# A token mixer on eight cores: state-space numerator to VectorE, a new order of the mixer's slots, and GpSimd's low weights placed behind the sine multiply

## The chip, the cores and the metric

One Trainium2 chip, all eight cores, each with the same program on a share of the batch: 4 of 32 sequences a core, no traffic between cores. A core has TensorE (PE), VectorE (DVE), ScalarE (ACT), GpSimd (POOL) and SyncE (SP), which issues the DMAs. The time is the device time of the slowest core in microseconds (us), median of several runs.

## The reference

Three parts, each added to the stream h (H = 128 rows of L = 1024 for each sequence):

```python
# 1 state-space kernel: x gives C, params give A, B, dt
Cc = Bc * C * (exp(dtA) - 1.0) / A
h = 2.0 * einsum('chn,hnl->chl', Cc, exp(dtA * ell)).real
# 2 token mixer on layernorm(h), 4 layers on a stream of width 128
y = silu(layernorm(s, l1w, l1b))
y = sconv(y, pr + 1j * pi, lr + 1j * li)        # complex decay along the rows
s = s + y * scl
y = layernorm(s, l2w, l2b)
s = s + W2 @ silu(W1 @ y + b1_) + b2_
h = h + Wout @ layernorm(s) + bout
# 3 base linear layer plus top-2 of 8 low-rank experts on layernorm(h)
h = h + base(x) + sum_of_two_experts(x)
```

All in float32. The large products of parts 2 (Wout) and 3 are done in three passes with a rounded high part and a remainder ("low weights") of each operand: high x high, low x high, high x low.

## The kernel before

**Front (0 to 40 us).** `par` holds the parameters. VectorE computes exp(dt) and lam by series (lines 725 to 789), ending in `turns`; ScalarE makes the magnitudes (29 exponentials, lines 525 to 530) and then scaled copies of the turns (lines 535 to 543), VectorE subtracts whole turns (`tab_d`, `far_d`, `turn_n`), ScalarE takes sines and cosines. The weights of the sum need a numerator (`nu_re`, `nu_im`, `mod`: seven 128x128 operations on GpSimd, lines 386 to 394, with two squares on ScalarE, lines 518 and 520, which stand ahead of the exponentials) and a reciprocal `inv2` on VectorE (lines 810 and 811).

**Table batches (40 to 90 us).** Sixteen batches of 8 heads: VectorE multiplies tables (`much_d`, `fine_d`), TensorE takes the product, ScalarE evicts it to `kt`. VectorE may be three batches ahead (`DB = 3`).

**Token mixer (98 to 171 us).** 16 pairs of a sequence and a layer (k = 0 to 15; sequence k % 4, layer k // 4) go through a pipeline of four stages; `slots` runs t = 0 to 18 and in slot t pair t is in stage 0, pair t-1 in stage 1, t-2 in stage 2, t-3 in stage 3. Each engine has its own order of work in a slot, written by hand, and semaphores between them:

- stage 0, first norm: VectorE `statistics`, `aggregate` (variance in `mv`), `ve` = variance + epsilon (line 981), GpSimd `rs` = ve to the power -1/2 (line 488), VectorE `xn` (line 959), TensorE transpose (line 1290), ScalarE `act_s` (silu, line 677).
- stage 1, decay: VectorE `uc` = act_s x cosine (line 976), GpSimd `us` = act_s x sine (line 484), VectorE two scans (lines 987, 991), cosine multiply (995) and sine multiply (999), TensorE adds both to the stream in PSUM (lines 1331, 1336).
- stage 2, second norm: like stage 0, with `zb` on ScalarE (line 669) at its end.
- stage 3, MLP: TensorE W1 x zb (line 1300), ScalarE four `hid` (line 657), TensorE b2 (line 1305, a product with one row of ones) and W2 x hid (line 1308). A float32 product is two passes on TensorE.

In the same slots ScalarE rounds the high weights (`wbh`, line 646) and GpSimd computes the low ones: `wbl` in 16 chunks of 128x580 (`rest_chunk`, line 470), one in each slot from t = 2 on, at the end of its slot; `wol` and `lbl` in quarters (`rest`, line 460), in slots 0 to 2, 17 and 18.

**Tail of the mixer.** Sequences 0 and 1 leave the pipeline in slot 16: `front_statistics` (line 1023), `front_norm` (`xz`), transposes, `zf`, `zh`, and `zl` (line 1041), then Wout (`front_wout`), `kt` update, and the split `xh`, `xl` (line 1070), for which the experts' matmuls wait.

**Final stage (170 to 239 us).** Line 1373 and its neighbours: for each sequence the base layer and experts on TensorE.

Of the kernel before, what the change touches and what calls it, by code (L numbers as in the profile page):

```python
# [16 lines left out]
P = 128  # L17
# [119 lines left out]
def build_program(nc, x1, x2, params, vecs_in, bin_in, win_t, w1_t, w2_t, b2_in, wout_t, wcat_t, bbase_in,  # L137
                  lora_b, out):
    with ExitStack() as ctx:
# [3 lines left out]
        def held(stack, name, shape, dt=F32):  # L143
# [16 lines left out]
        b2 = held(ctx, "b2", [1, NL, D])  # L160
# [6 lines left out]
        ones = held(ctx, "ones", [1, P])  # L167
# [102 lines left out]
        s_clamp, s_ea, s_low, s_nident, s_parts, s_joined, s_turned, s_whole, s_rem, s_rest_dt = (  # L270
            sem("k_" + n) for n in ("clamp", "ea", "low", "nident", "parts", "joined", "turned", "whole", "rem", "rest_dt"))
# [80 lines left out]
        def _(pool):  # L352
# [3 lines left out]
            g.memset(ones[:], 1.0)  # L356
# [153 lines left out]
        def _(act):  # L510
# [137 lines left out]
            def slot(t, stage):  # L648
                k = stage[3]
# [65 lines left out]
        def _(dve):  # L715
# [81 lines left out]

            dve.wait_ge(s_const, 2)
# [10 lines left out]
            dve.wait_ge(s_numer, 1)  # L809
            step(ts(inv2, mod, 0.5, None, ALU.mult))  # L810
            step(v.reciprocal(inv2, inv2))
# [150 lines left out]
            def slot(t, stage):  # L962
                norms = [(stage[q], q // 2) for q in (0, 2) if stage[q] is not None]
                k = stage[1]
                for n in norms:

                    if n[1] or t == 0 or t >= C:
                        statistics(*n)
                for n in norms:
                    aggregate(*n)  # L970
# [6 lines left out]
                w = normed(stage)  # L977
                if w is not None:
                    for k_, w_ in norms:
                        dve.wait_ge(t_mv[w_], k_ + 1)  # L980
                    ts(ve[:, t % 2, w], mv[:, t % 2, w, 1], EPS, None, ALU.add).then_inc(t_ve, 1)
# [176 lines left out]
        def _(pe):  # L1158
# [144 lines left out]
            def unhidden(k):  # L1303
                c, lay, u = seqs[k]
                mm(psum[:, STREAM[c], 0:D], ones[:], b2[:, lay], start=False, stop=False, skip_group_check=True)  # L1305
                for f in range(FC):
# [3 lines left out]
                ins.then_inc(t_w2, 1)  # L1310

            def slot(t, stage):
                k = stage[3]
                if k is not None:
                    hidden(k)
# [5 lines left out]
                    unhidden(k)  # L1321
                k = stage[1]
                if k is not None:
# [10 lines left out]
                if k is not None:  # L1334
                    pe.wait_ge(t_ms, k + 1)
                    mm(psum[:, STREAM[c], 0:D], scan_s[:, u], ident[:], start=False, stop=True, skip_group_check=True).then_inc(t_conv, 1)
# [166 lines left out]
```

## Time and profile before

| | |
|---|---|
| three runs | 241.98, 241.39, 241.91 us (median 241.91) |
| the profiled run | 241.35 us, span 239.6 us on the slowest core |
| spans of the eight cores | 238.4 to 239.6 us |
| busy share of the span | PE 87%, DVE 84%, ACT 54%, POOL 36% |
| first table batch on VectorE | starts at 40.33 us |
| first token statistics | start at 98.92 us |
| uc of slots 3, 4, 5, 15 and 16 | start at 109.71, 114.61, 117.97, 153.37 and 156.91 us |
| first experts' matmul | starts at 170.42 us |

The page was taken on the slowest core in one profiled execution. A row of the timeline gives the start and duration of an instruction, or of several alike in a row (x2), whose durations overlap; "idle before" is the engine's wait and what ended it. The chain is what the end hangs on, followed back link by link.

### The profile page before, as it was taken

The page shows a single profiled execution, that of the slowest core. Times are in us where ns is not written, and L with a number is a line of the kernel's source. Part 1 is how long each engine was busy: PE and PEld are TensorE (multiplying, and loading weights), DVE is VectorE, ACT ScalarE, POOL GpSimd, SP SyncE. Part 2 cuts the span into 40 slices and gives each one's busy share as a digit, 9 for nine tenths or more (in the row PEclk, how much of TensorE's full clock was granted, in tenths as well). Part 3 has the DMA queues.
Part 4 walks back from the last instruction along what each step waited for, and adds up shares of the span by engine and source line. Part 5 has one row for each costly group of instructions (what it writes and reads, how often), then busy time and mean ns, then how long its engine had stood idle before and what let it go on. Part 6 is the DMA issues. An engine that isn't in the chain of part 4 may idle for free.

```text
span 239.6 us, 4440 instructions; the slowest of 8 cores (238.4 to 239.6 us)
## 1 busy us (share of the span) xinstructions
PE 208.4 (87%) x1566; PEld 177.9 (74%) x1566; DVE 201.1 (84%) x526; ACT 129.3 (54%) x324; POOL 85.5 (36%) x131
## 2 busy tenths in 40 slices
PE   0469995898989899778999999978999999999991
PEld 0443574798989897336877877867899999899891
DVE  4977999999999997899989988983879976776852
ACT  3989997599384757345767767746252210301000
POOL 3889000000000001368778878868041040230400
PEclk9999999599999999999999999999999999999999
DMA  4999980000000000000000000000000200202002
GB/s 106 306 319 315 306 306 1 0 3 0 3 0 3 3 1 4 0 0 0 3 0 1 3 0 0 4 1 0 0 3 0 88 3 0 89 3 88 0 0 88
DMA packets 5719, 12.27 MB, mean 51 GB/s; under 512 B 577, under 2 KB 3521, under 8 KB 5186
## 3 DMA queue, kind: packets, MB, share of 16 engines
q1 hardware_dynamic: 5698, 12.00, 15.6%
q8 instruction: 12, 0.20, 0.3%
q14 instruction: 9, 0.07, 0.1%
HBM read 9.90 MB, written 2.10 MB: 50 GB/s over the span
## 4 chain that ended last, share of the span: by engine, by line
PE 50%; DVE 35%; ACT 7%; issue 5%; DMA 1%; POOL 0%; DVEq 0%
PE psum L1373 6%; PE psum L1375 6%; PE psum L1374 6%; PE psum L1308 6%; PE psum L1300 6%; DVE much_d L308 5%; DVE fine_d L311 5%; PE psum L1237 3%; ACT zb L669 3%; PE psum L1253 3%; PE psum L1305 2%; PE psum L1238 2%; DVE res L889 2%; DVE tab_d L837 2%; DVE far_d L837 2%
## 5 line engine op out<-in xcount | busy, mean ns | idle before, releaser
L1237 PE MATMUL psum<-much_d,fine_d 128*64 128x64 f32 x256 | 32.9, 232 | 3.0 <-DVE much_d L868 3.0
L1373 PE MATMUL psum<-wbh,xh 128*128 128x324 f32 (+1 forms) x96 | 33.4, 348 | 0.0
L1375 PE MATMUL psum<-wbh,xl 128*128 128x324 f32 (+1 forms) x96 | 32.5, 338 | 0.0
L1374 PE MATMUL psum<-wbl,xh 128*128 128x324 f32 (+1 forms) x96 | 32.5, 338 | 0.0
L1238 PE MATMUL psum<-much_d,fine_d 128*64 128x64 f32 x256 | 32.3, 229 | 0.0
L1237 PEld LDWEIGHTS psum<-much_d,fine_d 128*64 128x64 f32 x256 | 26.5, 145 | 4.5 <-DVE much_d L868 3.8
L444 POOL TENSOR_TENSOR rsk<-rsk,powers 128x3 f32<-128x3 f32 (+1 forms) x2 | 1.4, 715 | 72.9 <-DVE rsk L882 72.9
L622 ACT ACTIVATE kt<-psum 64x256 f32<-64x256 f32 (+1 forms) x32 | 18.9, 592 | 15.6 <-PE psum L1238 15.4
L1238 PEld LDWEIGHTS psum<-much_d,fine_d 128*64 128x64 f32 x256 | 26.6, 146 | 0.0
L470 POOL TENSOR_TENSOR wbl<-wraw,wbh 128x580 fp32r<-128x580 f32 x16 | 24.8, 1550 | 0.0
L657 ACT ACTIVATE hid<-psum,vecs 128x128 f32<-128x128 f32 x64 | 18.2, 368 | 7.5 <-PE psum L1300 7.5
L1300 PE MATMUL psum<-zb,w 128*128 128x128 f32 x128 | 18.4, 287 | 3.5 <-ACT zb L669 3.5
L1169 PE MATMUL psum<-wraw,over_l 128*128 128x512 f32 (+1 forms) x48 | 19.1, 547 | 2.0 <-DMA wraw<-wcat_t 2.0
L308 DVE TENSOR_TENSOR much_d<-xw,far_d 128x512 f32<-128x512 f32 x32 | 20.6, 684 | 0.1
L1300 PEld LDWEIGHTS psum<-zb,w 128*128 128x128 f32 x128 | 15.5, 191 | 6.9 <-ACT zb L669 6.9
L311 DVE TENSOR_TENSOR fine_d<-tab_d 128x512 f32<-128x512 f32 x32 | 20.6, 684 | 0.0
L1375 PEld LDWEIGHTS psum<-wbh,xl 128*128 128x128 f32 x96 | 18.0, 188 | 1.5
L1373 PEld LDWEIGHTS psum<-wbh,xh 128*128 128x128 f32 x96 | 18.1, 189 | 1.3
L1374 PEld LDWEIGHTS psum<-wbl,xh 128*128 128x128 f32 x96 | 18.1, 188 | 1.3
L1308 PE MATMUL psum<-w,hid 128*128 128x128 f32 x128 | 18.5, 288 | 0.0
L1308 PEld LDWEIGHTS psum<-w,hid 128*128 128x128 f32 x128 | 15.5, 191 | 1.9
L505 POOL TENSOR_TENSOR rso<-rso,powers 128x1 f32<-128x1 f32 x4 | 2.6, 647 | 39.5 <-DVE rso L1094 39.5
(249 smaller groups left out, 517.7 us busy)
## 6 DMA issues: line engine op xcount, KB each, us to landing
wraw<-wcat_t SPq DMA_DIRECT2D x4, 1160.0 KB, 15.1
w<-w_t SPq DMA_DIRECT2D x2, 1024.0 KB
out<-h SPq DMA_DIRECT2D x8, 162.0 KB, 3.7
out<-h SPq DMA_DIRECT2D x4, 188.0 KB, 2.4
winm<-win_t SPq DMA_DIRECT2D x1, 512.0 KB, 6.9
woraw<-wout_t SPq DMA_DIRECT2D x1, 512.0 KB, 13.1
lbraw<-lora_b SPq DMA_DIRECT2D x1, 512.0 KB, 13.5
bbase<-bbase_in SPq DMA_DIRECT2D x1, 512.0 KB, 14.2
```

Source lines behind the costliest of these rows:

```text
L308: yield tt(dst.rearrange("p h (a c) -> p h a c", c=C), xw[:, part, t, :].unsqueeze(2).broadcast_to(wide_x), far[:, part, :, t].rearrange(" ...
L311: yield tt(dst.rearrange("p h (b a) -> p h b a", a=8), near[:, part, 0, t].unsqueeze(2).broadcast_to(wide_p), near[:, 1 - part, 1, t].unsq ...
L470: tt(wbl[:, k, n], wraw[:, k, n], wbh[:, k, n].bitcast(F32), ALU.subtract).then_inc(w_lo, 1)
L622: ins = a(dst, src, ACT.Copy)
L1169: ins = mm(psum[:, bank, 0:cols_.stop - cols_.start], over_l[:], wraw[:, k, cols_], start=(k == 0), stop=(k == A - 1))
L1237: mm(o, fine_d[:, s % DB, 0, h], much, start=True, stop=False)
L1238: ins = mm(o, fine_d[:, s % DB, 1, h], much, start=False, stop=True)
L1300: mm(psum[:, bank, at:at + H], w1[:, lay, f * P:(f + 1) * P], zb[:, u], start=True, stop=True).then_inc(t_w1, 1)
L1308: ins = mm(psum[:, STREAM[c], 0:D], hid[:, u, f], w2[:, lay, f], start=False, stop=(f == FC - 1), skip_group_check=True)
L1373: mm(dst, xh[:, u, k, :], wbh[:, k, o:o + n], start=(k == 0), stop=False)
L1374: mm(dst, xh[:, u, k, :], wbl[:, k, o:o + n], start=False, stop=False)
L1375: return mm(dst, xl[:, u, k, :], wbh[:, k, o:o + n], start=False, stop=(bank == 4 and k == A - 1))
```

## The change

1. Front: the seven numerator operations go from GpSimd to VectorE, behind `base_t`; ScalarE's two squares go behind the exponentials; VectorE's scaling and reciprocal of `mod` go ahead of the wait for the last scaled copies.
2. Slots: `ve` goes from VectorE to ScalarE, at the start of its slot; VectorE takes stage 2 ahead of stage 0 in statistics; on TensorE b2 is a product over 128 rows (the first column of the identity, repeated), issued ahead of W2; W2 is cut in two pieces of two blocks, of which the second stands behind the transpose of stage 2; the sine scan goes ahead of that transpose.
3. GpSimd's chunks of `wbl`: none in slots 2 and 3, then one in each slot from 4 to 16, behind a wait for VectorE's sine multiply (`t_ms`); two in slot 17; the last one and the quarters of `lbl` wait for `zl`.

```diff
 def quarters_in(t):
-    return {0: [0], 1: [1, 2], 2: [3], LAST_PAIR0 + 1: [4, 5], LAST_PAIR0 + 2: [6, 7]}.get(t, [])
+    return {0: [0], 1: [1, 2], 2: [3]}.get(t, [])
+def chunks_in(t):
+    return {LAST_PAIR0 + 1: [13, 14]}.get(t, [t - 4] if 4 <= t <= LAST_PAIR0 else [])
...
-        b2 = held(ctx, "b2", [1, NL, D])
+        b2 = held(ctx, "b2", [P, NL, D])
...
-                if t > 0:
-                    for i in leading_in(t - 1):
-                        if i >= 2:
-                            rest_chunk(i - 2)
+                if t >= 4 and k is not None:
+                    pool.wait_ge(t_ms, k + 1)
+                for i in chunks_in(t):
+                    rest_chunk(i)
             slots(slot)
+            pool.wait_ge(f_zl, 1)
+            rest_chunk(15)
+            for i in range(4, 8):
+                rest(i)
             front_rstd(1)
...
+                w = normed(stage)
+                if w is not None:
+                    for k, w_ in [(stage[q], q // 2) for q in (0, 2) if stage[q] is not None]:
+                        act.wait_ge(t_mv[w_], k + 1)
+                    wait(act, t_rs, t - 1)
+                    a(ve[:, t % 2, w], mv[:, t % 2, w, 1], ACT.Copy, bias=EPS).then_inc(t_ve, 1)
...
-                for n in norms:
+                for n in reversed(norms):
...
-                    ts(ve[:, t % 2, w], mv[:, t % 2, w, 1], EPS, None, ALU.add).then_inc(t_ve, 1)
...
-            def unhidden(k):
+            def outer(k, pieces):
...
+                    mm(psum[:, STREAM[c], 0:D], ident[:, 0:1].broadcast_to([P, H]), b2[:, lay], start=False, stop=False,
+                       skip_group_check=True)
...
-                    unhidden(k)
+                    outer(last, (0, 1))
...
+                    pe.wait_ge(t_ms, k + 1)
+                    mm(psum[:, STREAM[c], 0:D], scan_s[:, u], ident[:], start=False, stop=True, skip_group_check=True).then_inc(t_conv, 1)
                 if stage[2] is not None:
                     turned(stage[2], 1)
+                if last is not None:
+                    outer(last, (2, 3))
                 if stage[0] is not None:
                     turned(stage[0], 0)
```

In the rows below the line numbers are those of the kernel they belong to. VectorE in the front, before, from `base_t` to the first use of the reciprocal (`wcol` holds `nu_re` to `inv2`):

```order
L796 TENSOR_TENSOR base_t<-base_t,base_w 128x256
L746 TENSOR_SCALAR tab_d<-turn_n 128x1024
L801 TENSOR_TENSOR turn_n<-turn_n,tab_d 128x1024
L746 TENSOR_SCALAR far_d<-turn_f 128x1024
L746 TENSOR_SCALAR far_d<-turn_f 128x896
L746 TENSOR_SCALAR tab_d<-turn_n 128x1024
L807 TENSOR_TENSOR turn_n<-turn_n,tab_d 128x1024
L810 TENSOR_SCALAR wcol<-wcol 128x128
L811 RECIPROCAL wcol<-wcol 128x128
L813 TENSOR_SCALAR wcol<-wcol,vecs 128x128
```

The same place after, from the last of the seven new operations on:

```order
L808 TENSOR_TENSOR wcol<-wcol 128x128
L810 TENSOR_TENSOR wcol<-wcol 128x128
L750 TENSOR_SCALAR tab_d<-turn_n 128x1024
L815 TENSOR_TENSOR turn_n<-turn_n,tab_d 128x1024
L750 TENSOR_SCALAR far_d<-turn_f 128x1024
L750 TENSOR_SCALAR far_d<-turn_f 128x896
L820 TENSOR_SCALAR wcol<-wcol 128x128
L821 RECIPROCAL wcol<-wcol 128x128
L750 TENSOR_SCALAR tab_d<-turn_n 128x1024
L824 TENSOR_TENSOR turn_n<-turn_n,tab_d 128x1024
L828 TENSOR_SCALAR wcol<-wcol,vecs 128x128
```

The numerator has come in ahead of the first whole turns, and the reciprocal has moved up past the last two operations on `turn_n`.

TensorE in one middle slot, before (L1300 is W1, L1305 b2, L1308 W2, L1290 a transpose):

```order
L1300 MATMUL psum<-zb,w 128x128 x4
L1305 MATMUL psum<-b,ones 128x128
L1308 MATMUL psum<-w,hid 128x128 x4
L1331 MATMUL psum<-ident,scan_c 128x128
L1290 MATMUL psum<-ident,xn 128x128
L1336 MATMUL psum<-ident,scan_s 128x128
L1290 MATMUL psum<-ident,xn 128x128
```

and after (L1310 is W1, L1327 b2, L1317 W2, L1300 a transpose):

```order
L1310 MATMUL psum<-zb,w 128x128 x4
L1327 MATMUL psum<-b,ident 128x128
L1317 MATMUL psum<-w,hid 128x128 x2
L1343 MATMUL psum<-ident,scan_c 128x128
L1345 MATMUL psum<-ident,scan_s 128x128
L1300 MATMUL psum<-ident,xn 128x128
L1317 MATMUL psum<-w,hid 128x128 x2
L1300 MATMUL psum<-ident,xn 128x128
```

Half of W2 now stands between the two transposes, and the sine scan ahead of the first.

GpSimd from slot 16 to the second sequence pair's `rsf`, before:

```order
L488 TENSOR_TENSOR rs<-ve,powers 128x1
L470 TENSOR_TENSOR wbl<-wraw,wbh 128x580
L474 TENSOR_TENSOR rsf<-vef,powers 128x2
L488 TENSOR_TENSOR rs<-ve,powers 128x1
L460 TENSOR_TENSOR lbl<-lbraw,lbh 128x256 x2
L470 TENSOR_TENSOR wbl<-wraw,wbh 128x580
L460 TENSOR_TENSOR lbl<-lbraw,lbh 128x256 x2
L474 TENSOR_TENSOR rsf<-vef,powers 128x2
```

and after:

```order
L479 TENSOR_TENSOR rs<-ve,powers 128x1
L461 TENSOR_TENSOR wbl<-wraw,wbh 128x580
L465 TENSOR_TENSOR rsf<-vef,powers 128x2
L479 TENSOR_TENSOR rs<-ve,powers 128x1
L461 TENSOR_TENSOR wbl<-wraw,wbh 128x580 x3
L451 TENSOR_TENSOR lbl<-lbraw,lbh 128x256 x4
L465 TENSOR_TENSOR rsf<-vef,powers 128x2
```

Three chunks and four quarters follow the last `rs`, where one chunk and four quarters did; the third chunk waits for `zl`.

## Rows read from the trace of the kernel before

**Rows 1.** The page's part on the chain that ended last, by engine, shares of span.
```profile
PE 50%; DVE 35%; ACT 7%; issue 5%; DMA 1%; POOL 0%; DVEq 0%
```

**Rows 2.** Chain through a middle slot, in order of time: start us, us, what.
```profile
131.29 0.47 ACT zb L669
...
131.80 1.16 PE psum L1300 x8
132.96 0.41 PE psum L1305 x2
133.37 1.09 PE psum L1308 x8
134.46 0.22 PE psum L1331 x2
134.68 0.12 PE psum L1290
```

**Rows 3.** Timeline, a middle slot: start us, us, engine, line, operation, tiles, count [idle before].
```profile
149.83 0.29 DVE L976 TENSOR_TENSOR uc<-act_s,turn_t 128x128 f32<-128x128 f32 x1
...
150.04 0.42 DVE L981 TENSOR_SCALAR ve<-mv 128x2 f32<-128x2 f32 x1
150.31 1.14 ACT L657 ACTIVATE hid<-psum,vecs 128x128 f32<-128x128 f32 x4 [0.51 <-PE psum L1300]
...
151.33 0.28 DVE L999 TENSOR_TENSOR scan_s<-scan_s,sin_s 128x128 f32<-128x128 f32 x1
151.53 0.72 DVE L959 TENSOR_SCALAR xn<-psum,mv,rs 128x128 f32<-128x128 f32 x2
...
152.55 0.27 PE L1290 MATMUL psum<-ident,xn 128*128 128x128 f32 x1
...
152.89 0.45 ACT L677 ACTIVATE act_s<-psum,vecs 128x128 f32<-128x128 f32 x1
...
153.37 0.29 DVE L976 TENSOR_TENSOR uc<-act_s,turn_t 128x128 f32<-128x128 f32 x1
```

**Rows 4.** Timeline of slot 16.
```profile
156.91 0.29 DVE L976 TENSOR_TENSOR uc<-act_s,turn_t 128x128 f32<-128x128 f32 x1
...
158.12 1.51 POOL L470 TENSOR_TENSOR wbl<-wraw,wbh 128x580 fp32r<-128x580 f32 x1
158.28 1.50 DVE L999 TENSOR_TENSOR scan_s<-scan_s,sin_s 128x128 f32<-128x128 f32 x1
```

**Rows 5.** Timeline of slots 3 and 4.
```profile
109.30 1.41 POOL L470 TENSOR_TENSOR wbl<-wraw,wbh 128x580 fp32r<-128x580 f32 x1
...
109.71 1.14 DVE L976 TENSOR_TENSOR uc<-act_s,turn_t 128x128 f32<-128x128 f32 x1
...
112.59 1.11 DVE L959 TENSOR_SCALAR xn<-res,mv,rs 128x128 f32<-128x128 f32 x1
...
114.61 0.29 DVE L976 TENSOR_TENSOR uc<-act_s,turn_t 128x128 f32<-128x128 f32 x1 [0.29 <-ACT act_s L677]
```

**Rows 6.** Busy time of each engine in two stretches of the front.
```profile
2.82:6.39 3.57, 0.00 (x0) 0.00 (x0) 3.29 (x15) 0.51 (x2) 0.19 (x3) 1.00 0.64 158
6.39:9.97 3.58, 0.96 (x4) 0.96 (x5) 3.46 (x9) 3.55 (x18) 3.42 (x9) 1.00 1.05 314
```

**Rows 7.** Timeline of the front.
```profile
14.04 2.58 ACT L535 ACTIVATE turn_n<-col,vecs 128x128 f32<-128x128 f32 x8 [0.72 <-DVE col L789]
...
23.14 0.33 DVE L810 TENSOR_SCALAR wcol<-wcol 128x128 f32<-128x128 f32 x1
...
23.51 0.95 DVE L811 RECIPROCAL wcol<-wcol 128x128 f32<-128x128 f32 x1
```

**Rows 8.** Timeline of VectorE from slot 16 to the first experts' matmul.
```profile
160.03 0.48 DVE L1023 BATCH_NORM_STATS2 bsf<-psum 128x6 f32<-128x128 f32 x2
...
165.24 0.75 DVE L1041 TENSOR_TENSOR zl<-zf,zh 128x256 fp32r<-128x256 f32 x1 [2.39 <-ACT zh L686]
...
169.58 0.69 DVE L1070 TENSOR_TENSOR xl<-kt,xh 128x512 fp32r<-128x512 f32 x1 [0.68 <-ACT xh L694]
```

More of the change, by code:

```diff
@@ L268, in build_program @@
         s_tab, s_tanh = sem("t_tab"), sem("t_tanh")
-        s_clamp, s_ea, s_low, s_nident, s_parts, s_joined, s_turned, s_whole, s_rem, s_rest_dt = (
-            sem("k_" + n) for n in ("clamp", "ea", "low", "nident", "parts", "joined", "turned", "whole", "rem", "rest_dt"))
+        s_clamp, s_ea, s_low, s_nident, s_parts, s_joined, s_turned, s_whole, s_rem, s_rest_dt, s_inv = (
+            sem("k_" + n) for n in ("clamp", "ea", "low", "nident", "parts", "joined", "turned", "whole", "rem", "rest_dt", "inv"))
         (t_bn, t_mv, t_xn, t_tp, t_s) = ([sem(f"t_{n}{w}") for w in "12"] for n in ("bn", "mv", "xn", "tp", "s"))
@@ L531, in _ @@
                 ins.then_inc(s_mag, 1)
+            act.wait_ge(s_par[1], 16)
+            a(na, par[:, A_IM], ACT.Square).then_inc(s_ea, 1)
+            act.wait_ge(s_ea, 2)
+            a(mod, a_, ACT.Square).then_inc(s_ea, 1)
             act.wait_ge(s_turns, 1)
@@ L796, in _ @@
             tt(base_t[:], base_t[:], base_w[:], ALU.subtract).then_inc(s_base, 1)
+            b_ = par[:, A_IM]
+            tt(nu_re, par[:, B_IM], b_, ALU.mult)
+            tt(nu_im, par[:, B_RE], b_, ALU.mult)
+            tt(nb, par[:, B_RE], a_, ALU.mult)
+            step(tt(nc_, par[:, B_IM], a_, ALU.mult))
+            tt(nu_re, nu_re, nb, ALU.subtract)
+            tt(nu_im, nu_im, nc_, ALU.add)
+            dve.wait_ge(s_ea, 3)
+            tt(mod, mod, na, ALU.add).then_inc(s_numer, 1)
             dve.wait_ge(s_const, 2)
@@ L804, in _ @@
                 whole_turns(far_d[:, 0, rows.start + 1:rows.stop + 1], turn_f[:, rows]).then_inc(s_whole, 1)
+            dve.wait_ge(s_numer, 1)
+            step(ts(inv2, mod, 0.5, None, ALU.mult))
+            v.reciprocal(inv2, inv2).then_inc(s_inv, 1)
             dve.wait_ge(s_mult, 4)
@@ L807, in _ @@
             tt(turn_n[:, 1], turn_n[:, 1], tab_d[:, 0, 1], ALU.subtract).then_inc(s_frac, 1)
-            dve.wait_ge(s_numer, 1)
-            step(ts(inv2, mod, 0.5, None, ALU.mult))
-            step(v.reciprocal(inv2, inv2))
+            dve.wait_ge(s_inv, 1)
             dve.wait_ge(s_vecs, 16)
@@ L964, in slot @@
                 k = stage[1]
-                for n in norms:
+                for n in reversed(norms):
                     if n[1] or t == 0 or t >= C:
                         statistics(*n)
-                for n in norms:
+                for n in reversed(norms):
                     aggregate(*n)
@@ L976, in slot @@
                     tt(uc[:, u], act_s[:, u], cos_t[:, lay], ALU.mult).then_inc(t_uc, 1)
[L977 to L980, printed above, removed]
-                    ts(ve[:, t % 2, w], mv[:, t % 2, w, 1], EPS, None, ALU.add).then_inc(t_ve, 1)
                 if k is not None:
@@ L1301, in hidden @@
                        stop=True).then_inc(t_w1, 1)
-            def unhidden(k):
+            def outer(k, pieces):
                 c, lay, u = seqs[k]
-                mm(psum[:, STREAM[c], 0:D], ones[:], b2[:, lay], start=False, stop=False, skip_group_check=True)
-                for f in range(FC):
+                for f in pieces:
                     pe.wait_ge(t_hid, FC * k + f + 1)
@@ L1309, in unhidden @@
                              skip_group_check=True)
-                ins.then_inc(t_w2, 1)
+                if FC - 1 in pieces:
+                    ins.then_inc(t_w2, 1)
             def slot(t, stage):
-                k = stage[3]
-                if k is not None:
-                    hidden(k)
+                last, k = stage[3], stage[1]
+                if last is not None:
+                    hidden(last)
+                    c, lay, u = seqs[last]
+                    mm(psum[:, STREAM[c], 0:D], ident[:, 0:1].broadcast_to([P, H]), b2[:, lay], start=False, stop=False,
+                       skip_group_check=True)
                     if t == LAST_PAIR0 + 2:
@@ L1331, in slot @@
                     mm(psum[:, STREAM[c], 0:D], scan_c[:, u], ident[:], start=False, stop=False, skip_group_check=True)
+                    pe.wait_ge(t_ms, k + 1)
+                    mm(psum[:, STREAM[c], 0:D], scan_s[:, u], ident[:], start=False, stop=True, skip_group_check=True).then_inc(t_conv, 1)
                 if stage[2] is not None:
                     turned(stage[2], 1)
-                if k is not None:
-                    pe.wait_ge(t_ms, k + 1)
-                    mm(psum[:, STREAM[c], 0:D], scan_s[:, u], ident[:], start=False, stop=True, skip_group_check=True).then_inc(t_conv, 1)
+                if last is not None:
+                    outer(last, (2, 3))
                 if stage[0] is not None:
```

20 lines of the change are left out of this document (1 added, 19 removed).

## The prediction, made before the changed kernel ran

> **What bounds the kernel now.** I read the shares of the chain that ended last first, then the chain through one middle slot of the token mixer, then the timelines of the slots that look different, and the front last. The chain is half TensorE and a third VectorE [rows 1], so no one engine is the limit; each stage has its own.
>
> In the middle slots one period is 3.54 us (uc 149.83 to uc 153.37 [rows 3]). The links of the chain are zb 0.47, the eight passes of W1 1.16, b2 0.41, the eight passes of W2 1.09, two passes of the cosine scan 0.22, the transpose 0.12, and hand-overs [rows 2]. All of TensorE's MLP stands ahead of the transpose for which the next zb waits.
>
> VectorE in the same slot works nearly without a break: uc at 149.83, the epsilon addition ve 0.42, the sine multiply at 151.33, the normalises at 151.53 and uc again at 153.37 [rows 3]. It is second in line.
>
> A third limit shows in three places where a VectorE operation with SBUF inputs starts while GpSimd runs a low-weight chunk (wbl, 1.4 to 1.6 us). uc takes 1.14 us in place of 0.29, its end falling 0.14 after the chunk's; xn from res takes 1.11 [rows 5]. In slot 16 the sine multiply takes 1.50 in place of 0.28 and ends 0.15 after the chunk [rows 4]. Normalises out of PSUM are not held: 0.72 for a pair while a chunk runs [rows 3].
>
> In the front VectorE gets through 15 instructions in 3.57 us, then 9 in 3.58 while GpSimd computes the numerator of the state-space weights (busy 3.42) [rows 6]. One of these nine was still running from before. ScalarE's scaled copies wait for the turns, the end of this long row of small instructions.
>
> **The change, part by part.** The profiled run took 241.35 us with a span of 239.6; the median of the runs shown is 241.91, 0.56 above. I sum against 241.35 and add 0.56.
>
> Front, numerator to VectorE. At the pace of the clean stretch (3.57 / 15 = 0.24 us an instruction) the held stretch's eight new instructions would take 1.9 to 2.0 us rather than 3.6: 1.6 us off the path to the turns. ScalarE can follow: its copies start at 14.04 after idling 0.72 [rows 7], and the two squares' wait for the parameters no longer stands ahead of its 29 exponentials, so that it can only be ready sooner. The seven instructions cost VectorE 7 x 0.24 = 1.7 us, in a gap of 1.5 (it idles until the copies end at 16.62, 14.04 + 2.58 [rows 7]): 0.0 to 0.2 lost.
>
> Front, reciprocal ahead of the last wait. Scaling and reciprocal (0.33 and 0.95 from 23.14 on, 1.36 us with the hand-overs [rows 7]) move into the 1.1 us that VectorE waits for the last scaled copies. I take 1.3 of 1.36 as gained, 0.7 if the gap is shorter. What follows on ScalarE (sines, each 1.6 earlier) is in time by a few tenths at the first table. The sixteen table batches behind it are VectorE's own work, so the front gives 1.6 + 1.3 = **2.9 us**, bounds 1.5 and 3.0.
>
> ve to ScalarE. VectorE loses a 0.42 us row, of which 0.2 stood between uc and the first scan. ScalarE gets it between act_s and hid, where it idles 0.51 [rows 3]. The trace has no such operation there; its price lies between nothing and the 0.42 of VectorE's row, I take 0.2, and the idle time hides either. Queued behind its wait are the four hid. Cover is missing only in slot 17, where the statistics come late: hid waits some 0.8 there, not on the path.
>
> b2 with 128 rows. TensorE's 0.41 [rows 2] falls to between 0.22 (two passes like the scan's) and 0.41; I take 0.3. The transfer grows from 2 to 256 KB, 0.8 us at the 314 GB/s of [rows 6], ahead of weights that nobody touches before 97 us: nothing.
>
> New order on TensorE. Between zb and the next transpose now stand W1 1.16, b2 0.3, half of W2 0.5, the two scans 0.45, the transpose: 3.54 - 0.55 - 0.1 + 0.22 = 3.1. That chain is no longer the limit. The late one becomes this, in us from uc: the scans and the sine multiply's start 1.37 (156.91 to 158.28, the slot with a short ve [rows 4]); to the normalise 0.20 (151.33 to 151.53); the normalise 0.40, hand-over 0.05; first transpose and the other half of W2 up to the second transpose 0.60 (five passes of 0.11 and a restart); to act_s 0.34 (152.55 to 152.89); to uc 0.48 [rows 3]. The sum is **3.44** against 3.54. The half of W2 that moved behind the first transpose is now ahead of the second, and that is where the gain goes. Its bounds are 3.26 (next paragraph) and 3.54.
>
> Chunks behind the sine multiply. GpSimd's chunk starts at 1.37 + 0.28 + 0.04 = 1.69 after uc and ends at 3.26, 0.2 ahead of the next uc at 3.44: nothing in the middle slots, and behind the chunk only the next us is queued, whose input is later anyway. As a held operation ended only with the chunk [rows 4, 5], 3.26 is also the shortest slot that I allow. The Trainium skill, SBUF — State Buffer, section "Who interferes with whom", says that a VectorE instruction with two SBUF inputs and a GpSimd one that reads SBUF block each other for the whole instruction, and that whoever issues first wins. By that rule the chunk at the end of each slot speaks against a slot under 3.26, without it the zb chain's 3.1 would be the least; the trace agrees with the rule in the stretched rows, and the sum uses 3.44 by either.
>
> No chunk in slots 2 and 3. uc of slot 3 is no longer held. It started at 109.71; I put it at 109.60 (ve gone) and the next one 3.45 later, at 113.05. It stood at 114.61 [rows 5]: **1.55 us** gained (1.2 to 1.7). From there twelve slots to uc of slot 16 took 156.91 - 114.61 = 42.30; at 3.45 they take 41.4: **0.9 us** (0 to 2.3).
>
> Tail. In slot 16 the multiply's 1.22 us block goes. The statistics that follow (160.03, 3.12 after uc [rows 8]) must now wait for the W2 half behind the transpose and come at 2.8: 0.3. The path from there to zl (165.24), 5.21 us, trades a W2 half for another: 0.3 less. zl took 0.75 beside GpSimd's work [rows 8], and ends some 0.3 sooner after its start, as chunk 14 is nearly through. That makes **0.9** (0.3 to 1.3). Then a loss: chunk 15 and four rests (0.7 each) now start when zl ends and keep GpSimd busy 4.2 us; xl, which both reads and writes SBUF, comes 3.6 us after zl's end [rows 8] and meets the last rest. The experts' matmuls wait for it. I take **-0.5**, between 0 and -0.65.
>
> Sum: 2.9 + 1.55 + 0.9 + 0.9 - 0.5 = 5.75. 241.35 - 5.75 = 235.6, and 0.56 on top: **236.2 us**. The final stage is TensorE's own and only moves.
>
> **The rivals.** (a) The slot reaches the port's floor, 3.26: twelve times 0.18 more, 2.2, so 234.0. For it: the hand-overs in my 3.44 may overlap. Against: each has its row.
> (b) The slot stays at 3.54, since the second transpose is as late as the first was: 0.9 and another 0.3 of the tail are missing, 237.4. For it: VectorE was nearly full in the old order too.
> (c) The front's gain does not reach the end of the table batches. TensorE's means of the weights and its joins of the rotation table stay where they are, so the first batch product cannot start 2.9 earlier. VectorE may run three batches ahead of it; if that does not suffice, 2 of the 2.9 us are lost: 238.2. Against it: VectorE never waits for a product in the batches before.
> (d) Slower than before: the chunks, 0.2 clear of uc, start later than I think, hold uc and then us, and all thirteen chunk slots stretch. From 3.95 us a slot on, the twelve steps lose what the rest gains (12 x 0.4 = 4.9); at 4.1 it is 243.8. Against it: the chunk's end at 3.26 would have to be 0.7 late.
>
> **How the numbers follow.** The forecast has 0.62, (a) 0.12, (b) 0.12, (c) 0.09, (d) 0.05. The range takes in (a), (b) and (c) and what the bounds of the front (1.4) and the tail (0.6) add up to in part, and leaves out (d): 234.0 to 238.5. Runs of this kernel cannot tell less than 0.3% (0.7 us) from no change; all cases but (d) are further away. (d) is slower at 0.04 and may end within the 0.3%, as a large miss of the other cases may: faster 0.94, same 0.02, slower 0.04.
>
> **What would show each step.** Right if: VectorE's instructions between 6 and 10 us run at 0.29 or less and the copies of turns start near 12.4; the first much_d is near 37.4 and the first token statistics near 96.0; uc takes 0.29 in slots 3 to 16; steps from uc to uc are near 3.45; the chunk ends before the next uc; xl is stretched once. Wrong if: uc or us wait behind chunks, hid delays W2, the first experts' matmul is late by more than 0.65, or the table batches show gaps on VectorE.

## The result, and the profile after

| | before | after |
|---|---|---|
| median of the runs compared | 241.39 us (five runs, 240.88 to 241.98) | 236.22 us (four runs, 235.96 to 236.65) |
| ratio | 1 | 0.9783, 95% interval 0.9766 to 0.9799 |
| span of the profiled run, slowest core | 239.6 us | 234.4 us (cores 233.1 to 234.4) |

One of the five runs of after was disturbed (251.77 us, one die at a granted clock of 0.82) and is not in the ratio. The time forecast was 236.2. The gain is 5.2 us where my sum had 5.75; the median of before also came out 0.5 lower than the one that I started from, and the two cancel. That the time agrees to a few hundredths is therefore luck; the terms of the sum are the better test.

The chain's shares after, from the page, by engine; it answers to [rows 1]:

```profile
PE 58%; DVE 24%; ACT 5%; DMA 4%; issue 4%; SPq 1%; POOL 1%; POOLq 0%; DVEq 0%; ACTq 0%
```

VectorE's share fell from 35% to 24%. The front in a window, in the columns of [rows 6] (time; then busy time and count of PE, PEld, DVE, ACT, POOL; clock, DMA share, GB/s):

```profile
6.60:9.97 3.37, 1.52 (x7) 1.53 (x8) 3.16 (x15) 3.37 (x17) 2.91 (x13) 1.00 1.03 317
```

In this stretch, the second of [rows 6], VectorE gets through 15 instructions where it got through 9. GpSimd is still busy for 2.91 us there, but with small instructions over a few columns. The timeline of the front, against [rows 7]:

```profile
12.80 2.58 ACT L532 ACTIVATE turn_n<-col,vecs 128x128 f32<-128x128 f32 x8 [1.11 <-DVE col L793]
...
13.96 0.39 DVE L803 TENSOR_TENSOR wcol<-par 128x128 f32<-128x128 f32 x1
...
19.11 0.95 DVE L821 RECIPROCAL wcol<-wcol 128x128 f32<-128x128 f32 x1
...
21.91 0.28 DVE L828 TENSOR_SCALAR wcol<-wcol,vecs 128x128 f32<-128x128 f32 x1
...
37.74 1.29 DVE L312 TENSOR_TENSOR much_d<-xw,far_d 128x512 f32<-128x512 f32 x2
```

The copies of turns start 1.24 earlier than before, the seven instructions of the numerator (13.96 to 15.86) fill VectorE's gap and overrun it by 0.3 (`tab_d` starts 0.40 after the copies' end, before 0.11), and the first much_d comes at 37.74 (before 40.33). Now a middle slot, first its chain (start us, us, what), against [rows 2]:

```profile
131.27 0.30 DVE uc L991
...
132.53 0.19 DVE scan_c L1005
...
132.77 0.49 PE psum L1343 x2
133.25 0.22 PE psum L1345 x2
133.48 0.15 PE psum L1300
133.62 0.45 PE psum L1317 x4
134.07 0.12 PE psum L1300
```

zb and W1 are off the chain, and half of W2 (L1317 x4) stands between the two transposes (L1300). The timeline of such a slot, against [rows 3]:

```profile
148.42 0.20 ACT L652 ACTIVATE ve<-mv 128x2 f32<-128x2 f32 x1
148.47 0.29 DVE L991 TENSOR_TENSOR uc<-act_s,turn_t 128x128 f32<-128x128 f32 x1
...
149.04 0.81 POOL L479 TENSOR_TENSOR rs<-ve,powers 128x2 f32<-128x2 f32 x1
...
149.28 0.45 DVE L1001 TENSOR_TENSOR_SCAN scan_s<-cols,us 128x128 f32<-128x128 f32 x1
...
149.84 0.28 DVE L1009 TENSOR_TENSOR scan_s<-scan_s,sin_s 128x128 f32<-128x128 f32 x1
...
150.04 0.72 DVE L974 TENSOR_SCALAR xn<-psum,mv,rs 128x128 f32<-128x128 f32 x2
...
150.19 1.41 POOL L461 TENSOR_TENSOR wbl<-wraw,wbh 128x580 fp32r<-128x580 f32 x1 [0.35 <-DVE scan_s L1009]
...
151.10 0.27 PE L1300 MATMUL psum<-ident,xn 128*128 128x128 f32 x1
...
151.41 0.46 ACT L681 ACTIVATE act_s<-psum,vecs 128x128 f32<-128x128 f32 x1
...
151.90 0.29 DVE L991 TENSOR_TENSOR uc<-act_s,turn_t 128x128 f32<-128x128 f32 x1 [0.68 <-ACT act_s L681]
```

The period is 3.44 (twelve times, slots 4 to 16); the chunk waits for the sine multiply and ends 3.13 after uc. uc of slots 3 and 4, against [rows 5]:

```profile
107.15 0.41 DVE L991 TENSOR_TENSOR uc<-act_s,turn_t 128x128 f32<-128x128 f32 x1
...
110.63 0.29 DVE L991 TENSOR_TENSOR uc<-act_s,turn_t 128x128 f32<-128x128 f32 x1
```

And from slot 16 to the experts, against [rows 4, 8]; the first line is slot 16's sine multiply:

```profile
153.27 0.28 DVE L1009 TENSOR_TENSOR scan_s<-scan_s,sin_s 128x128 f32<-128x128 f32 x1
...
154.74 0.50 DVE L1033 BATCH_NORM_STATS2 bsf<-psum 128x6 f32<-128x128 f32 x2 [0.87 <-PE psum L1317]
...
159.72 0.43 DVE L1051 TENSOR_TENSOR zl<-zf,zh 128x256 fp32r<-128x256 f32 x1 [2.15 <-ACT zh L690]
...
161.62 2.80 POOL L451 TENSOR_TENSOR lbl<-lbraw,lbh 128x256 fp32r<-128x256 f32 x4
...
163.74 1.23 DVE L1080 TENSOR_TENSOR xl<-kt,xh 128x512 fp32r<-128x512 f32 x1 [0.69 <-ACT xh L698]
...
165.11 0.48 PE L1386 MATMUL psum<-wbh,xh 128*128 128x512 f32 x1 [0.92 <-DVE xl L1080]
```

The sine multiply and zl are free; xl is now the stretched one (1.23 for 0.69), as it meets the four rests.

### The profile page after: what moved, and what is told of

Same layout as the page of the kernel before. It is cut to its first block, busy times and chain, and to the rows that moved or that the text cites. A ratio compares the mean times of both kernels' runs of the same rounds, so it can differ in the third digit from the quotient of the medians.

```text
span 234.4 us, 4455 instructions; the slowest of 8 cores (233.1 to 234.4 us)
## 1 busy us (share of the span) xinstructions
PE 206.2 (88%) x1566; PEld 177.6 (76%) x1566; DVE 195.8 (84%) x515; ACT 133.7 (57%) x342; POOL 77.2 (33%) x123
## 4 chain that ended last, share of the span: by engine, by line
PE 58%; DVE 24%; ACT 5%; DMA 4%; issue 4%; SPq 1%; POOL 1%; POOLq 0%; DVEq 0%; ACTq 0%
PE psum L1386 7%; PE psum L1388 7%; PE psum L1387 7%; PE psum L1179 5%; PE psum L1247 4%; DMA wraw<-wcat_t 4%; PE psum L1248 4%; PE psum L1317 3%; DVE scan_c L997 3%; DVE much_d L312 3%; DVE fine_d L315 3%; PE psum L1343 3%; ACT act_s L681 3%; PE psum L1263 3%; DVE scan_s L1001 2%
## 5 line engine op out<-in xcount | busy, mean ns | idle before, releaser
L1247 PE MATMUL psum<-much_d,fine_d 128*64 128x64 f32 x256 | 32.3, 229 | 2.7 <-DVE much_d L883 2.7
L1248 PE MATMUL psum<-much_d,fine_d 128*64 128x64 f32 x256 | 31.6, 226 | 0.0
L1247 PEld LDWEIGHTS psum<-much_d,fine_d 128*64 128x64 f32 x256 | 26.0, 142 | 4.2 <-DVE much_d L883 3.5
L1248 PEld LDWEIGHTS psum<-much_d,fine_d 128*64 128x64 f32 x256 | 26.0, 143 | 0.0
L461 POOL TENSOR_TENSOR wbl<-wraw,wbh 128x580 fp32r<-128x580 f32 x16 | 22.6, 1416 | 5.2 <-DVE scan_s L1009 4.7
L1317 PE MATMUL psum<-w,hid 128*128 128x128 f32 x128 | 21.3, 291 | 0.5 <-ACT hid L661 0.5
L1310 PE MATMUL psum<-zb,w 128*128 128x128 f32 x128 | 18.5, 288 | 0.4 <-ACT zb L673 0.3
L1317 PEld LDWEIGHTS psum<-w,hid 128*128 128x128 f32 x128 | 17.7, 194 | 1.2 <-ACT hid L661 0.7
L1310 PEld LDWEIGHTS psum<-zb,w 128*128 128x128 f32 x128 | 15.5, 191 | 3.9 <-ACT zb L673 3.8
```

The source lines that it names most:

```text
L461: tt(wbl[:, k, n], wraw[:, k, n], wbh[:, k, n].bitcast(F32), ALU.subtract).then_inc(w_lo, 1)
L1247: mm(o, fine_d[:, s % DB, 0, h], much, start=True, stop=False)
L1248: ins = mm(o, fine_d[:, s % DB, 1, h], much, start=False, stop=True)
L1310: mm(psum[:, bank, at:at + H], w1[:, lay, f * P:(f + 1) * P], zb[:, u], start=True, stop=True).then_inc(t_w1, 1)
L1317: ins = mm(psum[:, STREAM[c], 0:D], hid[:, u, f], w2[:, lay, f], start=False, stop=(f == FC - 1), skip_group_check=True)
```

## The experiments

My theory was the prediction's own sum: the front, one held uc, a shorter slot, a freer tail, a held xl, each a term of its own. The rivals: a term comes from another edit, or the terms depend on one another. Each kernel below is after with one edit unless said otherwise. A ratio is to before in the same comparison; the difference to after's 0.9783, times 241.4 us, is given in us. Each ratio is known to about 0.0015 either way, so such a difference is good to about 0.5 us, and the small ones rest on the traces as well.

**No wait for the sine multiply.**

```diff
-                if t >= 4 and k is not None:
-                    pool.wait_ge(t_ms, k + 1)
```

> The changed kernel (236.2 us) without GpSimd's wait for the sine multiply; the chunks stay in slots 4 to 17. Port theory (whoever starts first holds the other): the chunk is then free to start when rs ends, 1.38 us after uc (149.85), and the sine multiply starts at 1.37 (149.84), so the order in the middle slots is decided by a hundredth. In slot 16 rs is shorter and GpSimd comes first for certain: at least 1.0 us more, 237.2. If GpSimd wins in the middle slots too, the multiply takes 1.5 us in each and 12 x 1.2 us come on top: near 251. Rival (the wait is not needed, VectorE is not held): 236.2 and 0.28 us for every sine multiply.

Measured: 237.35 us, ratio 0.9834 (0.9819 to 0.9849), 1.2 more than after. Slots stay at 3.44 with the multiply at 0.28, though the chunk's row starts 0.02 ahead of it and the chunk is longer for it; only in slot 16, where rs normalises one sequence and is short, the chunk is far enough ahead to hold it. A middle slot and slot 16:

```profile
147.24 1.57 POOL L461 TENSOR_TENSOR wbl<-wraw,wbh 128x580 fp32r<-128x580 f32 x1
147.26 0.28 DVE L1006 TENSOR_TENSOR scan_s<-scan_s,sin_s 128x128 f32<-128x128 f32 x1
...
153.97 1.51 POOL L461 TENSOR_TENSOR wbl<-wraw,wbh 128x580 fp32r<-128x580 f32 x1
154.14 1.50 DVE L1006 TENSOR_TENSOR scan_s<-scan_s,sin_s 128x128 f32<-128x128 f32 x1
```

From uc of slot 16 to zl it is 9.04 us where after has 7.82, the whole 1.2. So the wait is worth slot 16's block and nothing else.

**Three quarters of W2 ahead of the transpose, one behind it.**

```diff
-                    outer(last, (0, 1))
+                    outer(last, (0, 1, 2))
...
-                    outer(last, (2, 3))
+                    outer(last, (3,))
```

> Three of W2's four blocks ahead of the cosine scan, one between the two transposes. My sum for the slot (3.44, through the second transpose, act_s and uc) loses two passes, 0.22: 3.22 a slot, 12 x 0.22 = 2.6 us less, 233.6. The chain through zb would be at about 3.2 as well (hid of block 2 is ready 1.7 us after W1 starts, W2 block 0.22, scans 0.45, transpose and zb 0.82), so a little more than 3.22 is possible: 234.2. Rival (the slot is bound elsewhere, VectorE or the port): 236.2, slots stay at 3.44.

Measured: 234.46 us, ratio 0.9718 (0.9705 to 0.9731), 1.6 less than after, with slots of 3.34. Both numbers missed what I had expected (3.22, at most 234.2). The chain is now the other one:

```profile
129.87 0.47 ACT zb L673
...
130.38 1.16 PE psum L1310 x8
131.53 0.22 PE psum L1327 x2
131.76 0.85 PE psum L1317 x6
...
133.06 0.12 PE psum L1300
```

With both scans (0.22 each) and two hand-overs these links sum to 3.34, so the slot is the later of two chains: through uc, 0.22 shorter than 3.44 by this edit, and through zb, 0.22 longer. I had put the zb chain at about 3.2, and it takes 3.34. By this reckoning, which no run isolates, it would take 3.34 - 0.22 = 3.12 without the extra quarter, the prediction's 3.1.

**All of W2 ahead of the transpose,** as in the old order, everything else new.

```diff
-                    outer(last, (0, 1))
+                    outer(last, (0, 1, 2, 3))
...
-                if last is not None:
-                    outer(last, (2, 3))
```

> All four blocks of W2 ahead of the scans and of both transposes. By the sum through uc alone the slot would lose 0.45 and stop at the chunk's end, 3.11 after uc: 12 x 0.33 = 4.0 less, 232.2. By my theory the other chain takes over: the last hid is ready 1.93 us after W1 starts, then one block 0.22, scans 0.45, transpose to zb 0.31, zb and hand-over 0.51, W1 again: 3.45 to 3.5 a slot, 236.3 to 236.9.

Measured: 237.60 us, ratio 0.9848 (0.9835 to 0.9862), 1.6 more than after; slots of 3.60, longer than the old 3.54 and than the 3.45 to 3.5 that I had expected. The chain (zb 0.47, W1 1.16, b2 0.22, W2 1.11, both scans 0.44, transpose 0.12, hand-overs) has b2 0.2 cheaper than [rows 2] but also the sine scan's 0.22 ahead of the transpose. So the split of W2 carries the shorter slot; the rest of the reordering alone loses a little.

**The epsilon addition back on VectorE,** behind uc.

```diff
-                    a(ve[:, t % 2, w], mv[:, t % 2, w, 1], ACT.Copy, bias=EPS).then_inc(t_ve, 1)
...
+                    ts(ve[:, t % 2, w], mv[:, t % 2, w, 1], EPS, None, ALU.add).then_inc(t_ve, 1)
```

> ve back on VectorE, behind uc. It reads and writes SBUF and stands beside GpSimd's us, so it takes 0.42 again; the sine multiply comes 1.50 after uc in place of 1.37 and the normalises follow: 0.13 a slot, 12 x 0.13 = 1.6 us, with the early slots and the tail 237.9 to 238.2. Rival (VectorE has room, ve on ScalarE brings nothing): 236.2.

Measured: 237.93 us, ratio 0.9837 (0.9820 to 0.9855), 1.3 more; slots of 3.57:

```profile
149.72 0.29 DVE L984 TENSOR_TENSOR uc<-act_s,turn_t 128x128 f32<-128x128 f32 x1
...
150.27 0.47 DVE L995 TENSOR_TENSOR_SCAN scan_c<-cols,uc 128x128 f32<-128x128 f32 x1
```

The scan starts 0.55 after uc instead of 0.32, is 0.09 shorter, and the slot grows by 0.13. The new order needs this edit: with the uc chain as the limit, it is on the path.

**Chunks from slot 2 on,** the multiply's wait kept, chunk 15 ahead of the tail.

```diff
-    return {LAST_PAIR0 + 1: [13, 14]}.get(t, [t - 4] if 4 <= t <= LAST_PAIR0 else [])
+    return {LAST_PAIR0 + 1: [15]}.get(t, [t - 2] if 2 <= t <= LAST_PAIR0 else [])
...
-                if t >= 4 and k is not None:
+                if t >= 2 and k is not None:
```

> Chunks in slots 2 to 17 with the wait for the sine multiply, one each, none behind zl. Theory: in slot 2 the chunk follows a quarter of wol and holds the next uc (0.9 us), in slot 3 it holds the normalise out of res (0.7 us); 1.6 lost, and 0.5 won at xl, since only the quarters are left behind zl: 237.3. Rival (the wait alone keeps the chunks out of VectorE's way): 235.7.

Measured: 237.08 us, ratio 0.9802 (0.9782 to 0.9821), 0.5 more than after. The held uc is back, and so is the held normalise out of res (1.33 for 0.34); the two together cost 1.44 from slot 3 to slot 4 (111.99 - 107.07 = 4.92 against 3.48):

```profile
106.58 1.42 POOL L461 TENSOR_TENSOR wbl<-wraw,wbh 128x580 fp32r<-128x580 f32 x1
107.07 1.08 DVE L990 TENSOR_TENSOR uc<-act_s,turn_t 128x128 f32<-128x128 f32 x1
...
109.58 1.41 POOL L461 TENSOR_TENSOR wbl<-wraw,wbh 128x580 fp32r<-128x580 f32 x1 [0.34 <-DVE scan_s L1008]
109.75 1.33 DVE L973 TENSOR_SCALAR xn<-res,mv,rs 128x128 f32<-128x128 f32 x1
...
111.99 0.29 DVE L990 TENSOR_TENSOR uc<-act_s,turn_t 128x128 f32<-128x128 f32 x1 [0.29 <-ACT act_s L680]
```

xl took 0.69 in it, as chunk 15 is no longer ahead of the rests. Waiting for the multiply does not help in slot 2, whose chunk stands behind a rest that came late, nor in slot 3, where VectorE still normalises out of SBUF behind the multiply. With 0.54 won at xl the traces would have 0.9 more than after; the ratio's 0.5 agrees with that within its error.

**The last four rests behind xl.**

```diff
             rest_chunk(15)
+            pool.wait_ge(f_xl, 1)
             for i in range(4, 8):
```

> The four quarters of lbl wait for the first xl. xl took 1.23 us beside them and TensorE idled 0.92 for it. Port theory: xl takes 0.69, the experts start 0.5 earlier, 235.7. Rival (xl is slow for another reason, or TensorE's end does not hang on it): 236.2.

Measured: 235.39 us, ratio 0.9759 (0.9746 to 0.9772), 0.6 less than after. xl takes 0.69 and the experts start 0.84 after its start (after: 1.37):

```profile
163.53 0.69 DVE L1081 TENSOR_TENSOR xl<-kt,xh 128x512 fp32r<-128x512 f32 x1 [0.69 <-ACT xh L699]
164.31 3.27 POOL L451 TENSOR_TENSOR lbl<-lbraw,lbh 128x256 fp32r<-128x256 f32 x4 [2.87 <-DVE xl L1081]
```

**The numerator back on GpSimd,** with ScalarE's squares where they were.

```diff
             (r2, zero, rad, inv, cr, ci, mag, c1, c2, c3, _, _, ire, iim) = (cols[:, i] for i in range(14))
+            b_ = par[:, A_IM]
+            pool.wait_ge(s_par[1], 16)
+            tt(nu_re, par[:, B_IM], b_, ALU.mult)
...
-            b_ = par[:, A_IM]
-            tt(nu_re, par[:, B_IM], b_, ALU.mult)
...
```

> Numerator back on GpSimd and the two squares ahead of the exponentials, the reciprocal stays early. Theory: VectorE's eight instructions between 6 and 10 us are held again, 1.6 us, less 0.1 for the gap that the numerator overfilled: 237.6 to 237.8. Rival (ScalarE sets the start of the scaled copies): 236.2 to 236.5.

Measured: 237.93 us, ratio 0.9837 (0.9820 to 0.9853), 1.3 more than after. The copies start at 13.85, the first much_d at 38.88. While the numerator's seven instructions run on GpSimd (0.45 to 0.52 each, from 6.07 to 9.40), four of VectorE's take 0.43 to 0.56 in place of 0.22 to 0.29, and four in a row 1.55 in place of 1.03; one takes 0.21.

**Scaling and reciprocal back behind the last wait.**

```diff
-            dve.wait_ge(s_numer, 1)
-            step(ts(inv2, mod, 0.5, None, ALU.mult))
-            v.reciprocal(inv2, inv2).then_inc(s_inv, 1)
             dve.wait_ge(s_mult, 4)
...
+            dve.wait_ge(s_numer, 1)
+            step(ts(inv2, mod, 0.5, None, ALU.mult))
+            v.reciprocal(inv2, inv2).then_inc(s_inv, 1)
```

> Scaling and reciprocal back behind the last whole turns, the numerator stays on VectorE. Theory: 1.3 us more on VectorE's path, 237.5. Rival (the first table waits for ScalarE's sines anyway): 236.2 to 236.5.

Measured: 237.61 us, ratio 0.9833 (0.9815 to 0.9852), 1.2 more. VectorE again idles in front of the last copies and does the reciprocal behind them; the first much_d comes at 38.83:

```profile
19.89 0.69 DVE L750 TENSOR_SCALAR tab_d<-turn_n 128x1024 f32<-128x1024 f32 x1 [1.10 <-ACT turn_n L540]
```

**b2 from one row.**

```diff
-                    mm(psum[:, STREAM[c], 0:D], ident[:, 0:1].broadcast_to([P, H]), b2[:, lay], start=False, stop=False,
+                    mm(psum[:, STREAM[c], 0:D], ones[:], b2[0:1, lay], start=False, stop=False,
...
```

> The changed kernel with b2 added as before, by a one-row matmul out of the row of ones, in its new place between W1 and W2. My theory: each of the two passes at that place takes about 0.2 us more on TensorE, and the slot does not follow, because TensorE stands idle for the scans' input and for the transpose anyway: 236.2 to 236.6, slots 3.44 to 3.46, the idle time ahead of the scan or the transpose 0.1 to 0.2 shorter. Rival: TensorE has no slack once half of W2 stands ahead of the scans, and each of twelve slots grows by the 0.1 to 0.2 that b2 gains: 237.5 to 238.5, slots 3.55 to 3.64.

Measured: 236.56 us, ratio 0.9807 (0.9793 to 0.9821), 0.6 more than after, spans of 233.4 to 234.5, slots of 3.44. In a middle slot TensorE alone shows the edit, here in this kernel and then in after:

```profile
132.47 0.48 PE L1329 MATMUL psum<-b,ones 1*128 1x128 f32 x2
132.88 0.71 PE L1319 MATMUL psum<-w,hid 128*128 128x128 f32 x4
133.43 0.47 PE L1345 MATMUL psum<-ident,scan_c 128*128 128x128 f32 x2
```

```profile
131.73 0.39 PE L1327 MATMUL psum<-b,ident 128*128 128x128 f32 x2
131.96 0.75 PE L1317 MATMUL psum<-w,hid 128*128 128x128 f32 x4
132.77 0.49 PE L1343 MATMUL psum<-ident,scan_c 128*128 128x128 f32 x2
```

From b2's start to W2's is 0.41 with one row and 0.23 with 128; from W2's start to the scan's it is 0.55 and 0.81, the wait for the scan's input taking up most of the difference. I had expected 0.2 a pass, and it is 0.1. So in the middle slots the 128 rows of b2 pay nothing in this order. They pay 0.10 once, from slot 4 to slot 5 (3.54 with one row, 3.44 with 128), where TensorE adds the stream from `res` ahead of the scan and has no wait to spare. Another 0.36 of the 0.6 comes in slot 0, where no b2 has run yet: GpSimd's rs starts 0.74 after the start of ve instead of 0.38 (core 3 of both runs). Why is not shown, and it is no price of b2.

**Everything but GpSimd's part:** chunks and rests where they stood before.

```diff
-                if t >= 4 and k is not None:
-                    pool.wait_ge(t_ms, k + 1)
-                for i in chunks_in(t):
-                    rest_chunk(i)
+                if t > 0:
+                    for i in leading_in(t - 1):
+                        if i >= 2:
+                            rest_chunk(i - 2)
...
```

> The changed kernel with GpSimd's low-weight chunks and rests where they stood before (slots 2 to 17, no wait for the sine multiply; rests in slots 17 and 18), all other parts of the change kept. My theory: uc of slot 3 is held again (1.1 us, slots 3 to 4 1.4 later), the sine multiply of slot 16 is held again (1.5 us, 1.2 later), xl is free again (0.69 us, 0.6 earlier); the middle slots stay at 3.44: 236.2 + 1.4 + 1.2 - 0.6 = 238.2. Rival: with the shorter slot the unplaced chunks also hold the sine multiply or uc in the middle slots, which then take 3.54 or more: 239.4 or more.

Measured: 238.40 us, ratio 0.9880 (0.9864 to 0.9895), 2.3 more than after. The holds are back as before, uc of slot 3 at 1.07 and the multiply of slot 16 at 1.49, and the middle slots stay at 3.44.

**GpSimd's part alone, on the kernel before:** the same edit the other way round.

```diff
-                if t > 0:
-                    for i in leading_in(t - 1):
-                        if i >= 2:
-                            rest_chunk(i - 2)
+                if t >= 4 and k is not None:
+                    pool.wait_ge(t_ms, k + 1)
+                for i in chunks_in(t):
+                    rest_chunk(i)
...
```

> The kernel before (241.4) with only GpSimd's part of the change: chunks from slot 4 on, each behind the sine multiply, 13 and 14 in slot 17, chunk 15 and the four rests behind zl. My theory: the parts add. uc of slot 3 takes 0.3 instead of 1.14, the sine multiply of slot 16 0.28 instead of 1.50, middle slots stay at 3.54, xl is held (0.6 lost): 241.4 - 1.4 - 1.2 + 0.6 = 239.4. Rival: with the epsilon addition still on VectorE the sine multiply comes 0.15 later, the chunk ends at 3.3 to 3.4 after uc and in the old order the held uc or us makes itself felt: middle slots 3.6 or more, 240.1 to 241.

Measured: 239.78 us, ratio 0.9932 (0.9919 to 0.9945); slots stay at 3.54. Here the parts do not add: 1.2% and 0.7% alone, 2.2% together, so 0.3% or 0.7 us come only with both. With the errors of the three ratios that is somewhere between 0.1 and 1.3 us; the traces give 0.9, the same on the cores of each kernel to within 0.1. The traces of the four kernels (core 5 of each) say where:

| us | before | GpSimd's part alone | all but it | after |
|---|---|---|---|---|
| uc of slot 3 to uc of slot 5 | 8.25 | 7.35 | 8.14 | 6.92 |
| uc of slot 16 to zl | 8.35 | 7.43 | 9.03 | 7.82 |
| zl | 0.73 | 0.42 | 1.01 | 0.43 |
| xl | 0.69 | 1.21 | 0.69 | 1.23 |

GpSimd's part saves 0.90 + 0.92 + 0.31 - 0.52 = 1.61 in the old order and 1.22 + 1.21 + 0.58 - 0.54 = 2.47 in the new one. The difference of 0.86 has three parts of about 0.3: slot 3, slot 16, and zl, which was held longer in the new order (1.01 for 0.73). In the old order the slot behind a held uc was 0.18 short of 3.54 (117.86 - 114.50 = 3.36), and without the hold 0.22 over it (116.83 - 113.07 = 3.76), so part of the hold was made good; in the new order that slot is 3.44 with and without it. In slot 16 VectorE of the old order, unheld, waits 0.40 for TensorE ahead of the statistics, and a hold of the multiply partly falls into that wait: from the multiply's start to the statistics it is 1.00 without the hold and 1.76 with it (158.18 to 159.94). In the new order half of W2 is queued behind the transposes and the scan passes, which wait for the held multiply, and the statistics wait for that half: 1.47 without the hold and 2.69 with it. First the old order without the hold, then the new one with it:

```profile
158.17 0.49 DVE L1034 BATCH_NORM_STATS2 bsf<-psum 128x6 f32<-128x128 f32 x2 [0.40 <-PE psum L1319]
```

```profile
154.45 1.49 DVE L1003 TENSOR_TENSOR scan_s<-scan_s,sin_s 128x128 f32<-128x128 f32 x1
...
157.14 0.49 DVE L1027 BATCH_NORM_STATS2 bsf<-psum 128x6 f32<-128x128 f32 x2 [0.87 <-PE psum L1311]
```

**Both improvements together:** three quarters of W2 ahead, and the rests behind xl.

> The changed kernel (236.2) with the two edits that each gained when made alone: three quarters of W2 ahead of the transpose and one behind (alone 234.5, slots of 3.34 us), and the last four low-weight rests behind xl (alone 235.4, xl 0.69 us). My theory: the two lie in different stages and add up. 12 slots of 3.34 instead of 3.44, two more such steps in the tail, and 0.6 to 0.8 off the experts' start: 236.2 - 1.75 - 0.8 = 233.7, ratio 0.968. Rival: the tail's gain is the same one in both (the rests meet xl because zl comes early), so only one of them counts: 234.4, ratio 0.972.

Measured: 234.06 us (233.87 to 234.14), ratio 0.9695 (0.9682 to 0.9708). The two add (0.9718 + 0.9759 - 0.9783 = 0.9694): xl 0.69, slots 3.34. It is the fastest kernel of the study, 3% below before.

## Why the prediction came out right, point by point

- **What bounds the kernel: right.** Of the three limits named, the zb chain was the first, the uc chain came next at the length given, and the holds by chunks cost about what their rows said.
- **Front: mechanism right, size 0.3 too large** (2.9 forecast, 2.6 measured at the first much_d, 40.33 to 37.74). From VectorE's first instruction to the copies it is 9.71 us (12.80 - 3.09) where it was 11.21, so 1.5 and not 1.6; and on this core the parameters came 0.26 later than on the one shown for before, which is no effect of the change that I can show. The medians of all eight cores put the same part at 1.4 (11.1 to 9.7), with the parameters 0.05 apart, and the whole way from the first instruction to much_d at 2.6 (37.3 to 34.6). From the copies to the line behind the last wait the gain is 1.35, against 1.3, but its parts are not the forecast ones: the numerator overran VectorE's gap by 0.3 (I had 0.0 to 0.2, and nothing in the sum), and what follows is 1.64 shorter (24.50 - 16.73 = 7.77 before, 21.91 - 15.78 = 6.13 after), as both later waits of VectorE, 0.20 and 1.08, are gone. The two single edits lost 1.3 and 1.2 us when undone. Rival (c) is out: everything gained at the copies and the reciprocal arrives at much_d.
- **No chunk in slots 2 and 3: right, 1.37 for 1.55.** uc of slot 4 comes 3.98 earlier, the first statistics 2.61. uc of slot 3 still takes 0.41, as us starts 0.2 ahead of it, and the step to slot 4 is 3.48. The 0.11 that I had put down to the missing ve did not come: from the first statistics to that uc it is 10.84, and it was 10.79.
- **Slot of 3.44: right, and nearly every link.** Measured in the order of the sum: 1.37, 0.20, 0.47, 0.59, 0.31, 0.49, together 3.43. One thing I had not seen: the chain of waits does not go through the normalise but through the cosine multiply and the scan passes on TensorE. Both arrive at the first transpose within 0.07 us (the first xn, 0.40 long, is ready at 150.44, the transpose starts at 150.51), so a shorter normalise alone would by this chain have gained nothing; no run tries it. Twelve slots gave 1.03, forecast 0.9. Rival (b) is out by the period, and (a) as well.
- **b2: wrong as to its price** (0.22, not 0.3). I had counted it in the zb chain alone, and the one-row run shows no gain from it in a middle slot and 0.10 in all at slot 4.
- **ve on ScalarE: 0.20 as taken.** "The idle time hides it" holds in the middle slots (the first hid starts 0.81 after W1, as before). In slot 17, where I had seen that cover is missing, W2 waits 0.50 for hid; the transposes behind it wait for VectorE's xn anyway. Its removal from VectorE is what the new chain needed, 0.13 a slot.
- **Chunks behind the multiply: right,** ending 3.13 after uc, not 3.26, since a chunk that is not fought over takes 1.41. The rule of the Trainium skill (SBUF — State Buffer, "Who interferes with whom") that whoever issues first blocks the other agrees with the stretched rows: the multiply 1.50 and uc 1.08, both ending 0.15 after the chunk, xl 1.23, ending 0.55 after the last rest, not much less than the 0.69 that it takes alone. It does not agree with GpSimd's instructions over a few columns, which leave VectorE's at their length (below), nor with the middle slots of the run without the wait, where the chunk's row starts 0.02 ahead and the multiply is not held; there the measurement decides. Rival (d) had no ground: the chunk was 0.3 clear of uc.
- **Tail: right, 0.83 for 0.9.** Statistics 2.84 after uc (2.8 forecast), 4.98 from there to zl (5.21 before), zl 0.43. I had priced the multiply's block as removed from the old order; in the new one it would have cost 0.3 more, which the last pair of runs shows and no step of mine had. **xl: -0.54 for -0.5.**

The measured terms add up to 2.61 + 1.37 + 1.03 + 0.83 - 0.54 = 5.30, and the first experts' matmul starts 5.31 earlier (170.42 to 165.11). The sum of 5.75 was thus 0.45 too large: 0.3 in the front, 0.2 in slot 3 and 0.1 in the tail with xl, less 0.1 for the twelve slots. The forecast time does not show it, because the medians of before differ by as much. Of the signs that I had named, four came out a little off: the copies start at 12.80 (near 12.4), the first much_d at 37.74 (near 37.4), the first statistics at 96.31 (near 96.0), and uc of slot 3 takes 0.41 and not 0.29.

Still open: why a uc held in the old order is partly made good in the next slot and not in the new one, and why zl is held longer in the new order. The table shows both, no run isolates them.

## What to carry to other kernels

Price a queued half against both chains: moving work behind a transpose takes it off one loop and puts it into the other, and the best split is where the two are nearest to equal (slots of 3.60, 3.34 and 3.44 us with none, one and two quarters behind). Where a long GpSimd instruction can be placed, put it directly behind VectorE's last instruction that takes its data from SBUF (a normalise with one such input was held too, 1.33 for 0.34), and look at whoever comes at its far end; the same order that shortens a loop can make a hold dearer. A change of three parts is not tested by their sum: here some 0.7 us belonged to no part alone.

## What the runs showed of the hardware that was not expected

- GpSimd's instructions over few columns did not hold VectorE, however long they were busy: in the front of after a power over 128x4 takes 1.02 us (from 6.10), and the three two-input 128x128 instructions of VectorE that start beside it take 0.28 to 0.30, as elsewhere; rs, a power over 128x2, takes 0.81 us, and the scan beside it takes 0.45; in the front 13 small GpSimd instructions, 2.91 us busy, left VectorE's pace at 3.37 / 15 = 0.22 us.
- A chunk that starts while VectorE reads only PSUM takes 1.41 us, and 1.42 with a uc held behind it; one that starts 0.02 behind VectorE's cosine multiply (153.95 and 153.97 in the run without the wait) takes 1.51. I read the 0.1 as the chunk's own wait, and take it that whoever it holds costs it nothing.
- A pass with one row of weights between passes of 128 costs TensorE 0.1 more each (0.41 against 0.23 for two), although it reads less.
